# A decoder kernel: one scan input and the key rotation handed from VectorE to GpSimd, and the order of two rotations swapped in the last stage

## The chip, the core and the metric

The kernel runs on one core of a Trainium2 chip. The metric is the device time of one execution in microseconds (us), lower is better. PE is TensorE, DVE is VectorE, ACT is ScalarE, POOL is GpSimd, SP is SyncE, which here only issues DMAs.

## What is computed

The reference is one decoder layer in float32 on 2048 tokens (32 sequences of 64) of width 512: x plus a selective-scan mixer, then x plus cross attention with rotary embedding, then x plus a gated low-rank feed-forward. Cut to the two parts that matter here:

```python
# mixer: 1024 channels, 16 states, for every state n
dA = exp(dt * A[:, n]);  u = dt * x
h  = dA * h + u * B[n]           # scan over the 64 tokens of a sequence
y += h * C[n]
# attention: 32 query heads of 128 in 8 groups; one k and one v for a group
k = k * cos + rotate_half(k) * sin
q = q * cos + rotate_half(q) * sin
o = softmax(mask(q @ k.T / sqrt(128))) @ v
```

## The kernel before, in words

**Blocks and stages.** Tokens go in 4 blocks of 512. `iterations` (L421) runs five rounds: round 0 does the mixer of block 0 alone; rounds 1 to 3, the steady blocks, do the mixer of block i beside the attention of block i-1; round 4, the last stage, does the attention of block 3 alone. Every engine has its own program, a function `one(i, mamba, attn, nxt)` with its order written out by hand, and they meet through semaphores. A `Stage` is a counting semaphore with so many steps for a block. `hold` puts a lone semaphore increment in front of the next instruction.

**Two states at a time.** In a steady block, `steps` (L429) loops over jj (8 pairs); p is 0 or 1. Step (jj, p) handles state 2jj+p of the scan and the q of head pair 2jj+p+2, the scores of pair 2jj+p+1 and the probabilities of pair 2jj+p. A state is done in four chunks c of 128 x 1024 elements (two channel tiles). The buffer `hs` holds one slot for each chunk, `dA` two slots for the decays.

**VectorE** (step, L1252): for chunks 0 and 1 `scan_input` (L1118: hs = u times B, both inputs in SBUF), two `scan`s (L1125), `times_c` (L1133: hs times C), the mask of the scores (L1187), `times_c` of chunk 1, the maximum (L1193); the same for chunks 2 and 3 with the reciprocal (L1197); then `rope_q` (L1148), two products of the q just projected, which lies in PSUM. After it, at p = 0 only, `rope_k` (L1172) rotates the k of the next group: k1 times cos into kT (L1142), kr times sin (L1143), the difference into kT (L1146), all of 128 x 512. k1 holds a k as stored in DRAM, kr the same k with its two halves of partitions swapped.

**GpSimd** (`sum_y`, L701): after each `times_c` it issues a DMA that adds the chunk to y (buffer `xc`, L706). It waits for each such DMA two issues later (`landed`, L696) and then raises `yad`. `yad` is what lets VectorE write the slot again (L1120) and what the gating with silu(z) at the block's end waits for (L1321). In round 0 GpSimd also makes all scan inputs (`feed`, L721, product at L731), because VectorE has only scans there.

**ScalarE** (step, L893): moves transposed probabilities (`evac_pt`, L864), then at p = 1 `turn_k` (L830) copies the halves of kT, swapped, into k2T; then the decays of the next chunks (L888), the exponentials (L853), the move of o (L876) and the normalisation (L861).

**TensorE** (step, L1587): transposes the probabilities (L1537), first half of the output projection (L1576), the scores of the next head pair (L1526 with kT, L1528 with k2T), second half of the output projection, values (L1552), then the q projection (L1496) into the same PSUM banks the scores were read from; at p = 1 the v projection (L1510).

**SyncE's queue** (step, L548): loads wq into slot p of `wa` (L450); at p = 0 it waits for `krdy` and loads the next k, three DMAs (L514, L516); at p = 1 it loads wv (L560); then wo (L458); then, after the four `times_c` of the state, the rows of B and C for the state after next (L567). The k of group 0 is loaded at the end of the round before (L608 to L610).

**The last stage.** q and the output are projected in three passes with split operands. GpSimd makes the high and the low part of wq and wo (L666, L668). ScalarE makes the swapped q (L827, L828). VectorE makes the low part of o (L1247), then `rope_q`, then, at p = 0, `rope_k`; TensorE computes the scores after both halves of the output projection.

## Time and profile before

| what | value |
|---|---|
| median of 3 runs | 2399.12 us |
| fastest and slowest of them | 2396.54 and 2408.8 us |
| span of the profiled execution | 2396.3 us |
| its own time, the run next to that span | 2396.54 us |
| busy: PE | 2107.1 us, 88% |
| busy: DVE | 1786.4 us, 75% |
| busy: ACT | 1059.8 us, 44% |
| busy: POOL | 588.9 us, 25% |
| mean DMA rate | 137 GB/s |

Times in the profile are counted from the start of the span. An engine's busy time leaves out register, branch, semaphore and DMA-issuing instructions. In a timeline, a row is a group of equal instructions: start, duration (of all of them together when there is an "x2"), engine, line, operation, and in brackets how long the engine stood idle before it and what ended that. Instructions of one engine overlap by about 0.08 us, so the distance of two starts is a little less than the duration. The steady blocks' states run from about 520 to 865, from 1058 to 1410 and from 1600 to 1955.

### The profile page before, as it was taken

The numbers are of one execution on the slowest core, as the hardware profiler recorded it, in microseconds if no ns is written. First come the engines' busy times: TensorE is split into PE (matmuls) and PEld (weight loads), VectorE is DVE, ScalarE is ACT, GpSimd is POOL, SyncE is SP. The second block draws the span as 40 slices with busy tenths as digits, with TensorE's granted clock in tenths as the row PEclk, the third lists the DMA queues.
The fourth block names the chain that finished last, engine by engine and source line by source line (L and its number), as shares of the span: only waits on it lengthen the run. The fifth ranks groups of instructions, "written<-read, shape, count | busy, mean of one in ns | idle before, by whom it ended". The sixth has DMA issues, their size and how long they took to land.

```text
span 2396.3 us, 27137 instructions
## 1 busy us (share of the span) xinstructions
PE 2107.1 (88%) x8244; PEld 1194.4 (50%) x8248; DVE 1786.4 (75%) x1801; ACT 1059.8 (44%) x2613; POOL 588.9 (25%) x405
## 2 busy tenths in 40 slices
PE   6877888989999979989999979989999987799987
PEld 2332453445555534445555534445555533577763
DVE  3499994389999975289999985279999984355533
ACT  2544441465565522365665522365655521243330
POOL 0099981001111120001111110001111120566530
PEclk9888999899999989899999989889999999799888
DMA  1468893148888771238888871238888772122210
GB/s 62 166 152 198 213 213 121 54 133 187 181 177 187 166 173 53 72 123 179 176 189 179 181 172 60 72 106 172 176 196 175 171 173 82 65 90 97 88 44 18
DMA packets 110074, 328.98 MB, mean 137 GB/s; under 512 B 12945, under 2 KB 13073, under 8 KB 107569
## 3 DMA queue, kind: packets, MB, share of 16 engines
q0 software_dynamic: 35328, 127.94, 28.7%
q1 hardware_dynamic: 68912, 189.58, 26.3%
q10 hardware_dynamic: 5760, 10.49, 1.2%
q8 instruction: 45, 0.74, 0.1%
q14 instruction: 29, 0.23, 0.0%
HBM read 183.00 MB, written 14.94 MB: 83 GB/s over the span
## 4 chain that ended last, share of the span: by engine, by line
DVE 40%; PE 31%; issue 18%; DMA 5%; ACT 3%; DVEq 1%; POOL 1%; SPq 1%; POOLq 0%; ACTq 0%; PEldq 0%
DVE hs L1130 13%; PE acc L1443 5%; DVE hs L1137 5%; DVE hs L1300 5%; PE pq L1488 4%; DMA xc<-hs 3%; DVE hs L1121 3%; DVE qr L1167 2%; PE pq L1732 2%; PE pq L1496 2%; PE pq L1526 2%; PE acc L1655 2%; PE pk L1732 2%; PE acc L1565 2%; DVE sc L1187 1%
## 5 line engine op out<-in xcount | busy, mean ns | idle before, releaser
L706 POOL DMA_DIRECT2D xc<-hs x192 | 165.8, 866 | 1301.6 <-DVE hs L1137 1263.9
L1130 DVE TENSOR_TENSOR_SCAN hs<-dA,hs 128x1024 f32<-128x1024 f32 x192 | 428.9, 2276 | 0.0
L888 ACT ACTIVATE dA<-dt,aneg 128x504 f32<-128x504 f32 x384 | 253.5, 707 | 250.9 <-DVE hs L1130 250.7
L1496 PE MATMUL pq<-qT,wa 128*128 128x512 f32 x768 | 354.8, 616 | 9.2 <-DVE sc L1187 9.2
L1576 PE MATMUL acc<-wb,oT 128*128 128x512 f32 x768 | 351.7, 602 | 3.6 <-ACT oT L876 3.6
L1137 DVE TENSOR_TENSOR hs<-hs,bc 128x1024 f32<-128x1024 f32 x256 | 307.9, 1205 | 2.2
L853 ACT ACTIVATE pr<-sc,mx 128x64 f32<-128x64 f32 x512 | 170.8, 335 | 247.4 <-DVE mx L1193 247.4
L1443 PE MATMUL acc<-xnT,wa 128*128 128x512 f32 x512 | 232.2, 607 | 11.5 <-PE acc L1443 4.4
L1496 PEld LDWEIGHTS pq<-qT,wa 128*128 128x128 f32 x768 | 146.9, 197 | 183.8 <-issue 173.7
L1121 DVE TENSOR_TENSOR hs<-u,bc 128x1024 f32<-128x1024 f32 x192 | 226.3, 1219 | 8.2 <-ACT xc L976 5.9
L1526 PE MATMUL pq<-kT,qp 128*128 128x64 f32 x1024 | 190.9, 289 | 41.2 <-DVE kT L1146 16.3
L1576 PEld LDWEIGHTS acc<-wb,oT 128*128 128x128 f32 x768 | 141.1, 193 | 147.5 <-issue 143.4
L1526 PEld LDWEIGHTS pq<-kT,qp 128*128 128x128 f32 x1024 | 159.0, 205 | 78.3 <-issue 61.2
L1443 PEld LDWEIGHTS acc<-xnT,wa 128*128 128x128 f32 x512 | 96.4, 193 | 145.5 <-issue 130.5
L1528 PE MATMUL pq<-k2T,qr 128*128 128x64 f32 x768 | 154.4, 284 | 0.0
L1528 PEld LDWEIGHTS pq<-k2T,qr 128*128 128x128 f32 x768 | 122.4, 201 | 0.0
L731 POOL TENSOR_TENSOR qp<-u,bc 128x1024 f32<-128x1024 f32 x32 | 92.9, 2904 | 107.8 <-ACT xc L976 107.6
L1187 DVE COPY_PREDICATED sc<-mask,pq 128x512 f32<-128x512 int32 x64 | 46.7, 729 | 88.3 <-PE pq L1528 45.6
L731 POOL TENSOR_TENSOR qr<-u,bc 128x1024 f32<-128x1024 f32 x32 | 100.2, 3130 | 7.6 <-DVE hs L1300 7.6
L1079 DVE SCALAR_TENSOR_TENSOR xc<-acc,cw,xc 128x504 f32<-128x504 f32 (+2 forms) x96 | 69.9, 734 | 42.1 <-ACT xc L811 39.6
L1510 PEld LDWEIGHTS pk<-wv,ctxT 128*128 128x128 f32 x768 | 87.5, 192 | 27.4 <-issue 26.4
L1510 PE MATMUL pk<-wv,ctxT 128*128 128x128 f32 x768 | 92.0, 278 | 7.7 <-ACT oT L876 7.7
(200 smaller groups left out, 3312.7 us busy)
## 6 DMA issues: line engine op xcount, KB each, us to landing
xc<-hs POOLq DMA_DIRECT2D x240, 512.0 KB, 6.9
bc<-bc_rows SPq DMA_DIRECT2D x64, 512.0 KB, 7.5
wa<-in_wq SPq DMA_DIRECT2D x64, 512.0 KB, 10.2
wb<-in_wo SPq DMA_DIRECT2D x64, 512.0 KB, 5.8
wa<-in_wx SPq DMA_DIRECT2D x16, 512.0 KB, 4.2
wa<-in_wz SPq DMA_DIRECT2D x16, 512.0 KB, 4.9
wb<-in_ow SPq DMA_DIRECT2D x16, 512.0 KB, 7.2
k<-k_rows SPq DMA_DIRECT2D x32, 256.0 KB, 11.1
```

Source lines behind the costliest of these rows:

```text
L731: G.tensor_tensor(inputs[c % 2].rearrange("p (d t) -> p d t", t=T), u[:, 2 * c:2 * c + 2, :], bc[:, p, 0:1, :].to_broadcast([P, 2, T]), AL ...
L853: ins = S.activation(pr[:, b, :], sc[:, b, :], ACT.Exp, bias=mx[:, b:b + 1], accum_out=sm[:, b:b + 1])
L888: ins = S.activation(to[:, :, 1:SEQ], dt[:, s, :].rearrange("p (b t) -> p b t", t=SEQ)[:, :, 1:SEQ], ACT.Exp, scale=aneg[:, s, bass.ds(jj ...
L1121: V.tensor_tensor(hs[:, c, :].rearrange("p (d t) -> p d t", t=T), u[:, 2 * c:2 * c + 2, :], bc[:, p, 0:1, :].to_broadcast([P, 2, T]), ALU. ...
L1130: V.tensor_tensor_scan(out=hs[:, c, :], data0=dA[:, c % 2, :], data1=hs[:, c, :], initial=0.0, op0=ALU.mult, op1=ALU.add).then_inc(scd.sem, 1)
L1137: V.tensor_tensor(h3, h3, bc[:, p, 1:2, :].to_broadcast([P, 2, T]), ALU.mult).then_inc(hcd.sem, 1)
L1443: ins = M.matmul(banks(s % 4), wa4((s // 2) % 2)[:, k, (s % 2) * P:(s % 2 + 1) * P], xnT[:, k, :], start=(k == 0), stop=(k == KE - 1))
L1496: ins = M.matmul(pq[:, h, :], wa4(p)[:, k, h * P:(h + 1) * P], qT[:, k, :], start=(k == 0), stop=(k == KE - 1))
L1510: ins = M.matmul(pk[:, 1, t * D:(t + 1) * D], ctxT[:, k, t * P:(t + 1) * P], wv[:, k, :], start=(k == 0), stop=(k == KE - 1))
L1526: ins = M.matmul(pq[:, 0, seq], qp[:, b, :], kT[:, seq], start=True, stop=not mamba)
L1528: ins = M.matmul(pq[:, 0, seq], q2[:, b, :], k2T[:, seq], start=False, stop=True)
L1576: ins = M.matmul(acc[:, t, :], oT[:, h, t * P:(t + 1) * P], wb2(o % 2)[:, h, :], start=False, stop=(stop and h == 1))
```

## The change

In the steady blocks the scan input of chunk 0 is made by GpSimd (`feed_first`) into a buffer of its own, `uin`, right after the four accumulate issues of the state before; VectorE makes the inputs of chunks 1 to 3. GpSimd also rotates the next k (`rotate_k`), in the state with p = 0, after the issue of chunk 1's accumulate and ahead of chunk 2's. The result stays in k1; ScalarE copies it into kT besides the two swapped copies into k2T. The k of the group after is loaded from SyncE's queue at p = 1, in front of that step's wq, as soon as `k2r` says that k1 was copied; one load for group 1 stands ahead of the steps, and group 0 of the next block comes with the last of these loads. `landed` and `yad` are gone: VectorE waits on the accumulates' own semaphores. `steps` runs the first pair outside the loop on all engines that use it. In the last stage `rope_k` stands ahead of `rope_q`.

```diff
@@ -405,6 +408,10 @@
...
+        def summed(i, c, states):
+            return (i - (c == 0)) * (16 * NS) + 16 * states
         block = ctx.enter_context(nc.Block())
...
         s_hold = sem("held_on_its_own")
@@ -428,7 +435,9 @@
...
-            with eng.Fori(0, NS // 2 - 1) as jj:
+            one(0, 0, False)
+            one(0, 1, False)
+            with eng.Fori(1, NS // 2 - 1) as jj:
                 one(jj, 0, False)
...
             one(NS // 2 - 1, 0, True)
@@ -511,9 +520,10 @@
...
-                    eng.dma_start(k1[:, :], kscr[b, g]).then_inc(s_k1, 16)
+                    at = b * KVH + g
+                    eng.dma_start(k1[:, :], krows[at]).then_inc(s_k1, 16)
                     for h in range(2):
-                        eng.dma_start(kr[h * 64:(h + 1) * 64, :], kscr[b, g, (1 - h) * 64:(2 - h) * 64, :]).then_inc(
+                        eng.dma_start(kr[h * 64:(h + 1) * 64, :], krows[at, (1 - h) * 64:(2 - h) * 64, :]).then_inc(
                             s_kr, 16)
...
                 def load_last_v(g):
@@ -548,13 +558,17 @@
...
                         if not tail:
+                            if mamba and p == 1:
+                                eng.wait_ge(k2r.sem, k2r.upto(blk, 1) + jj)
+                                hold(eng)
+                                load_k(0, blk * KVH + jj + 2)
                             load_wa_j(i, z_uses + 2, jj, p, a["wq"][jj * 2 + (2 + p)])
-                            if p == 0:
+                            if p == 0 and not mamba:
                                 eng.wait_ge(krdy.sem, krdy.upto(blk, 0) + jj)
...
                                 load_k(blk, jj + 1)
-                            elif mamba:
+                            elif p == 1 and mamba:
                                 eng.wait_ge(vd.sem, vd.upto(blk, jj))
...
                                 eng.dma_start(wv[:, :, :], a["wv"][jj + 1]).then_inc(s_wv, 16)
@@ -568,6 +582,9 @@
...
                 if mamba and attn:
+                    eng.wait_ge(k2r.sem, k2r.upto(blk, 0))
+                    hold(eng)
+                    load_k(blk, 1)
                     steps(eng, step)
...
                     for jj in range(NS // 2):
@@ -605,9 +622,7 @@
...
                             eng.wait_ge(s_est[n], 16 * (first_unit[NS] // 2))
-                    eng.wait_ge(krdy.sem, krdy.upto(i, -1))
-                    hold(eng)
-                    load_k(i, 0)
+                        load_k(0, 0)
                     if nxt:
...
                         hold(eng)
@@ -693,22 +708,44 @@
...
-                def landed(jj, p, c):
-                    eng.wait_ge(s_y[c], (i - (c == 0)) * (16 * NS) + jj * 32 + (16 * p + 16))
-                    eng.sem_inc(yad.sem, 1)
-                def sum_y(jj, p, first=False, last=False):
+                def feed_first(jj, p, first=False):
+                    eng.wait_ge(s_bc[p], i * (8 * NS) + jj * 16 + 16)
+                    hold(eng)
+                    if first:
+                        eng.wait_ge(ur.sem, ur.upto(i, 0))
+                    else:
+                        eng.wait_ge(scd.sem, scd.upto(i, NCH * (p - 1)) + jj * (2 * NCH))
+                    hold(eng)
+                    G.tensor_tensor(
+                        uin[:, :].rearrange("p (d t) -> p d t", t=T), u[:, 0:2, :],
+                        bc[:, p, 0:1, :].to_broadcast([P, 2, T]), ALU.mult).then_inc(in0.sem, 1)
+                def sum_y(jj, p, last=False, turn=False):
...
                                     accum_op=ALU.add).then_inc(s_y[c], 16)
-                        if c >= 2:
-                            landed(jj, p, c - 2)
-                        elif not first:
-                            landed(jj - 1 if p == 0 else jj, 1 - p, c + 2)
+                        if turn and c == 1:
+                            rotate_k(jj + 1)
+                    if not last:
+                        feed_first(jj + p, 1 - p)
+                def rotate_k(g):
+                    eng.wait_ge(s_k1, (i - 1) * (16 * KVH) + g * 16 + 16)
+                    hold(eng)
+                    eng.wait_ge(s_kr, (i - 1) * (32 * KVH) + g * 32 + 32)
+                    hold(eng)
+                    G.tensor_tensor(k1[:, :], k1[:, :], cosT[:, :], ALU.mult).then_inc(kt1.sem, 1)
+                    G.tensor_tensor(kr[:, :], kr[:, :], sinT[:, :], ALU.mult).then_inc(kt2.sem, 1)
+                    eng.wait_ge(kt1.sem, kt1.upto(i - 1, 0) + g)
+                    hold(eng)
+                    eng.wait_ge(kt2.sem, kt2.upto(i - 1, 0) + g)
+                    hold(eng)
+                    G.tensor_tensor(k1[:, :], k1[:, :], kr[:, :], ALU.subtract).then_inc(krdy.sem, 1)
@@ -744,27 +781,22 @@
...
                         begin_sum(k, 0)
-                    for c in range(1, NCH):
-                        eng.wait_ge(s_y[c], 16 * NS)
-                    eng.sem_inc(yad.sem, NS * NCH)
                 if mamba and attn:
-                    eng.wait_ge(yad.sem, yad.upto(i, -1))
-                    hold(eng)
+                    feed_first(0, 0, first=True)
                     eng.wait_ge(y0r.sem, y0r.upto(i, NCH - 1))
                     hold(eng)
-                    sum_y(0, 0, first=True)
+                    sum_y(0, 0, turn=True)
                     sum_y(0, 1)
                     with eng.Fori(1, NS // 2 - 1) as jj:
-                        sum_y(jj, 0)
+                        sum_y(jj, 0, turn=True)
                         sum_y(jj, 1)
...
                     sum_y(NS // 2 - 1, 1, last=True)
-                    for c in (2, 3):
-                        landed(NS // 2 - 1, 1, c)
                 if not mamba:
-                    eng.wait_ge(yad.sem, yad.upto(i - 1, NS * NCH - 1))
+                    for c in range(NCH):
+                        eng.wait_ge(s_y[c], summed(i - 1, c, NS))
                     split_wq(0, 0)
...
                     split_wq(0, 1)
@@ -830,8 +862,10 @@
...
                     eng.wait_ge(krdy.sem, krdy.upto(blk, 0) + g)
-                    S.activation(k2T[0:64, :], kT[64:128, :], ACT.Copy)
-                    S.activation(k2T[64:128, :], kT[0:64, :], ACT.Copy).then_inc(k2r.sem, 1)
+                    eng.wait_ge(sd.sem, sd.upto(blk, -1) + g * 2)
+                    S.activation(kT[:, :], k1[:, :], ACT.Copy)
+                    S.activation(k2T[0:64, :], k1[64:128, :], ACT.Copy)
+                    S.activation(k2T[64:128, :], k1[0:64, :], ACT.Copy).then_inc(k2r.sem, 1)
...
                     eng.wait_ge(vd.sem, vd.upto(blk, 0) + g)
@@ -1117,17 +1151,24 @@
...
-                eng.wait_ge(yad.sem, yad.upto(i, NCH * (p - 1) + c) + jj * (2 * NCH))
+                if not (isinstance(jj, int) and jj == 0 and p == 0):
+                    eng.wait_ge(s_y[c], summed(i, c, p) + jj * 32)
                 V.tensor_tensor(
                     hs[:, c, :].rearrange("p (d t) -> p d t", t=T), u[:, 2 * c:2 * c + 2, :],
-                    bc[:, p, 0:1, :].to_broadcast([P, 2, T]), ALU.mult).then_inc(inr.sem, 1)
+                    bc[:, p, 0:1, :].to_broadcast([P, 2, T]), ALU.mult).then_inc(inl.sem, 1)
...
                 at = jj * (2 * NCH)
-                eng.wait_ge(inr.sem, inr.upto(i, NCH * p + c) + at)
+                if c == 0:
+                    if not (isinstance(jj, int) and jj == 0 and p == 0):
+                        eng.wait_ge(s_y[0], summed(i, 0, p) + jj * 32)
+                    eng.wait_ge(in0.sem, in0.upto(i - 1, p) + jj * 2)
+                else:
+                    eng.wait_ge(inl.sem, inl.upto(i - 1, (NCH - 1) * p + c - 1) + jj * (2 * (NCH - 1)))
                 eng.wait_ge(dar.sem, dar.upto(i, NCH * p + c) + at)
-                V.tensor_tensor_scan(out=hs[:, c, :], data0=dA[:, c % 2, :], data1=hs[:, c, :], initial=0.0,
+                V.tensor_tensor_scan(out=hs[:, c, :], data0=dA[:, c % 2, :],
+                                     data1=uin[:, :] if c == 0 else hs[:, c, :], initial=0.0,
                                      op0=ALU.mult, op1=ALU.add).then_inc(scd.sem, 1)
...
             def times_c(i, jj, p, c):
@@ -1173,8 +1214,9 @@
...
-                    eng.wait_ge(sd.sem, sd.upto(blk, -1) + g * 2)
-                    rope(k1[:, :], kr[:, :], kT[:, :], cosT[:, :], sinT[:, :], kt1, kt2, krdy,
+                    if not mamba:
+                        eng.wait_ge(sd.sem, sd.upto(blk, -1) + g * 2)
+                    rope(k1[:, :], kr[:, :], k1[:, :] if mamba else kT[:, :], cosT[:, :], sinT[:, :], kt1, kt2, krdy,
                          lambda s: s.upto(blk, 0) + g)
...
                 def mask_scores(jj, o):
@@ -1256,7 +1298,6 @@
...
                         eng.wait_ge(s_bc[p], i * (8 * NS) + jj * 16 + 16)
-                        scan_input(i, jj, p, 0)
                         scan_input(i, jj, p, 1)
...
                         scan(i, jj, p, 1)
@@ -1283,9 +1324,9 @@
...
                     if attn and not tail:
+                        if not mamba and p == 0:
+                            rope_k(jj + 1)
                         rope_q(jj, p + 2)
-                        if p == 0:
-                            rope_k(jj + 1)
@@ -1318,7 +1359,7 @@
...
                         if attn and s % 2 == 0:
-                            eng.wait_ge(yad.sem, yad.upto(i, (NS - 1) * NCH + s // 2))
+                            eng.wait_ge(s_y[s // 2], summed(i, s // 2, NS))
                         elif s >= 2 and s % 2 == 0:
...
                         elif not attn and s == 0:
@@ -1516,7 +1557,6 @@
...
                         eng.wait_ge(q2r.sem, q2r.upto(blk, o) + jj * 2)
-                        eng.wait_ge(krdy.sem, krdy.upto(blk, o // 2) + jj)
                         eng.wait_ge(k2r.sem, k2r.upto(blk, o // 2) + jj)
...
                         eng.wait_ge(qrdy.sem, qrdy.upto(0, o) + jj * 2)
```

## Rows read from the trace of the kernel before

**Rows 1.** The page of the kernel before: its first line.
```profile
span 2396.3 us, 27137 instructions
```

**Rows 2.** Windows, 524 to 698: us; busy PE, PEld, DVE, ACT, POOL; clock; DMA.
```profile
524.00:698.00 174.00, 163.88 (x751) 96.39 (x753) 173.58 (x145) 101.20 (x292) 27.60 (x32) 0.99 0.81 175
```

**Rows 3.** VectorE timeline, two states: start, us, engine, line, operation [idle before].
```profile
1191.54 1.22 DVE L1166 TENSOR_TENSOR qp<-pq,cosT 128x1024 f32<-128x1024 f32 x1
...
1193.80 2.35 DVE L1121 TENSOR_TENSOR hs<-u,bc 128x1024 f32<-128x1024 f32 x2
...
1201.57 0.73 DVE L1187 COPY_PREDICATED sc<-mask,pq 128x512 f32<-128x512 int32 x1
...
1215.15 0.68 DVE L1142 TENSOR_TENSOR kT<-k,cosT 128x512 f32<-128x512 f32 x1
...
1217.14 2.35 DVE L1121 TENSOR_TENSOR hs<-u,bc 128x1024 f32<-128x1024 f32 x2
...
1238.49 2.35 DVE L1121 TENSOR_TENSOR hs<-u,bc 128x1024 f32<-128x1024 f32 x2
```

**Rows 4.** Timeline, TensorE, the same two states.
```profile
1200.59 0.39 PE L1528 MATMUL pq<-k2T,qr 128*128 128x64 f32 x2
...
1214.07 0.65 PE L1537 MATMUL pk<-ident,pr 128*128 128x128 f32 x4 [1.44 <-ACT pr L861]
...
1218.67 0.41 PE L1526 MATMUL pq<-kT,qp 128*128 128x64 f32 x2 [0.52 <-ACT k2T L834]
...
1226.94 7.13 PE L1496 MATMUL pq<-qT,wa 128*128 128x512 f32 x16
```

**Rows 5.** Timeline, ScalarE, the same stretch.
```profile
1214.76 0.60 ACT L867 ACTIVATE pz<-pk 128x512 f32<-128x512 f32 x1 [0.75 <-PE pk L1537]
1217.26 0.63 ACT L833 ACTIVATE k2T<-kT 64x512 f32<-64x512 f32 x1 [1.90 <-DVE kT L1146]
```

**Rows 6.** GpSimd timeline: a four-column operation, and an accumulate of a steady block.
```profile
908.69 1.04 POOL L658 TENSOR_TENSOR rs<-ve,mhalf 128x4 f32<-128x4 f32 x1 [12.18 <-DVE ve L1056]
...
1192.19 0.86 POOL L706 DMA_DIRECT2D xc<-hs  x1 [0.34 <-issue]
```

**Rows 7.** Timeline, the SyncE queue's DMA issues.
```profile
1193.65 0.83 SPq L514 DMA_DIRECT2D k<-k_rows  x1
1194.67 1.35 SPq L516 DMA_DIRECT2D kr<-k_rows  x2
...
1213.84 0.34 SPq L450 DMA_DIRECT2D wa<-in_wq  x1
```

**Rows 8.** DMA issues from 1015 to 1330: count, KB each, median us to landing.
```profile
wa<-in_wq SPq DMA_DIRECT2D x13, 512.0 KB, 10.7
...
wa<-in_wz SPq DMA_DIRECT2D x3, 512.0 KB, 3.6
```

**Rows 9.** Timeline, block 0, with a VectorE product beside GpSimd's.
```profile
204.33 0.87 POOL L718 DMA_DIRECT2D xc<-hs  x1
...
204.41 1.22 DVE L1137 TENSOR_TENSOR hs<-hs,bc 128x1024 f32<-128x1024 f32 x1
...
204.92 2.92 POOL L731 TENSOR_TENSOR qp<-u,bc 128x1024 f32<-128x1024 f32 x1
```

**Rows 10.** Line 731 in block 0: count, ns min/median/max.
```profile
L731 POOL TENSOR_TENSOR qp<-u,bc x32: 2343/2916/3287, 123.6 to 343.7; 128x1024 f32<-128x1024 f32 x32
```

**Rows 11.** Timeline of the last stage, two places.
```profile
2068.61 2.34 POOL L668 TENSOR_TENSOR wq_lo<-wa,wq_hi 128x1024 fp32r<-128x1024 f32 x1
2068.81 3.21 DVE L1143 TENSOR_TENSOR qr<-qr,sinT 128x1024 f32<-128x1024 f32 x1
...
2150.98 2.40 POOL L668 TENSOR_TENSOR wq_lo<-wa,wq_hi 128x1024 fp32r<-128x1024 f32 x1
...
2153.32 1.23 DVE L1142 TENSOR_TENSOR qp<-pq,cosT 128x1024 f32<-128x1024 f32 x1 [2.20 <-ACT qr L828]
...
2159.79 0.41 PE L1526 MATMUL pq<-kT,qp 128*128 128x64 f32 x2 [2.44 <-DVE kT L1146]
```

9 lines of the change are left out of this document (6 added, 3 removed).

## The prediction, made before the changed kernel ran

> **What bounds the kernel now.** I read the page first: the span is 2396.3 us [rows 1]. The windows by stretch come next. In the steady blocks VectorE is busy 173.6 of 174 us and TensorE 163.9 [rows 2]: VectorE sets the pace, TensorE is 6% behind it. Then the timeline of VectorE over two states, a pair. Its inputs for chunks 0 and 1 start at 1193.80 and again at 1238.49 [rows 3], so a pair takes 44.69 us, and no row between them shows idle time. TensorE's only larger gaps in that pair are 1.44 and 0.52 us [rows 4], so its own work is some 42.1 us (163.9 of 174) to 42.7 (without the two gaps). A change that frees VectorE can win at most about 2.3 us a pair before TensorE becomes the bound. There are 7 pairs with a key rotation in each of 3 steady blocks: 21. GpSimd is busy 27.6 us of 174 [rows 2], which looks like room; whether it is depends on whether both engines can work at once, so I read block 0 and the last stage, where they do.
>
> **Do they run side by side?** In the last stage VectorE's product of qr and sinT, both in SBUF, takes 3.21 us; it began 0.20 us after a GpSimd product of 2.34 us, and ends 1.07 us after it [rows 11]. Its normal time is about 1.2 us (its partner at 1191.54 took 1.22 [rows 3]). So it stood still until GpSimd was done. The other way round, in block 0, GpSimd's product at 204.92 takes 2.92 us where the fastest of its kind takes 2.34, beside a VectorE product of two SBUF inputs that ended 0.71 us into it [rows 9, 10]. Whoever comes second waits. rope_q, whose q lies in PSUM, runs its full speed beside GpSimd (1.23 us at 2153.32, the first 0.06 us of it under GpSimd's product [rows 11]; a weak row).
> The Trainium skill, "SBUF — State Buffer", section "Who interferes with whom", says the same and more: a VectorE instruction with two SBUF inputs and a GpSimd instruction that reads SBUF exclude each other for a whole instruction. By that rule the scans, whose two inputs both lie in SBUF here, would stop GpSimd too, and the sum would be the one I forecast. No row of the kernel before has a GpSimd product beside such a scan.
>
> **Step 1, the scan input of chunk 0.** VectorE loses one of two instructions that take 2.35 us together: 1.13 us a state by distance of starts. GpSimd takes it over at 2.34 us [rows 10]. It stands behind chunk 3's accumulate, which was issued at 1192.19, 0.65 us after rope_q began at 1191.54 [rows 3, 6]. In block 0 a product starts 0.59 us after an accumulate's issue [rows 9]; with 0.1 for the longer waits it starts 1.35 us after rope_q's start and ends at 3.7. rope_q covers 2.26 us of that (1191.54 to 1193.80). The input of chunk 1 (1.13) then waits for GpSimd and ends at 4.85; the first scan starts there. Before, it started at 2.26 + 2.27 = 4.53. So a state is 0.3 us slower, a pair 0.6. Bounds: if nothing collides, the scan starts when GpSimd is done, at 3.7, and a pair gains 1.6; if the product came 1 us later than I have it, a pair loses 2.6. The input before the block's first state is hidden behind softplus (gain 1.1 a block), while between the two states of the last pair there is no rope_q: the scan starts at about 3.75 instead of 2.27 (loss 1.5), and 0.3 comes on entering it. Together 0.7 a block, 2 us.
>
> **Step 2, the rotation of k.** VectorE loses three instructions, 1215.15 to 1217.14 [rows 3]: 2.0 us a pair. GpSimd gets three products of 512 columns. No row has that size. From below it is half of 2.34, 1.17 us; from above, a product of four columns takes 1.04 us [rows 6], and on a line from there to 2.34 one of 512 takes 1.69. That short one raises to a power, so I take the lower end, of which, by the blocked row (the 3.21 us ended 1.07 after GpSimd), about 1.03 shuts out VectorE. They are queued behind chunk 1's accumulate and fall on two inputs, two scans and two products with C, all with two SBUF inputs; the one gap of another kind ahead, the maximum, is over by then. I take all three as exclusive: 3.1 us. Bounds: 0 (GpSimd works beside the scans) and 3 x 1.69 = 5.1. Should GpSimd instead starve until rope_q, chunk 2's and 3's accumulates and the next scan input, all queued behind the rotation, come late, and the first scan with them; I get about the same loss (some 3.5 us), so the choice of order decides little.
>
> **Step 3, loads and copies.** At p = 1 the queue now waits for k2r before it loads k and then wq. Probabilities of that step are turned at 1214.07, ScalarE moves them from 1214.76 to 1215.36 [rows 4, 5], then come three copies of 0.63: k2r is up 3.2 us after 1214.07. The three k DMAs take 2.4 us to issue (1193.65 to 1196.02 [rows 7]), so wq goes out at +5.7 us instead of at 1213.84, before +0. TensorE wants it at 1226.94, which is +12.9, or +12.4 once the 0.52 us wait is gone [rows 4]. That leaves 6.7 us to land. Loads of wq take a median of 10.7 us, behind a crowd of others; a lone one of the same size takes 3.6 [rows 8]. So wq is between 3.1 us early and 4.0 late. The crowd (accumulates of chunks 2 and 3, rows of B and C) is partly gone by then, but k's 512 KB are ahead in the same queue: I take 1.5 late. Would it show? The scores are ready at 1200.98 and VectorE masks them at 1201.57 [rows 3, 4]: only 0.6 us of slack, and I count half of the lateness, 0.8 us a pair, for the bound 0 to 2.5. wv and wo behind it have more time. The third copy on ScalarE (0.63) lies beside TensorE's output projection; ScalarE is busy 101 of 174 us [rows 2]. Direct waits instead of `yad` save VectorE nothing where it does not idle.
>
> **Step 4, the last stage.** TensorE waits 2.44 us for kT in each of 7 pairs [rows 11]. Rotated first, k would fill the 2.20 us in which VectorE waits for ScalarE's swapped q (until 2153.32). But GpSimd's product at 2150.98 ends at 2153.38 just there, and k's first product has two SBUF inputs: it waits for it. Then 2.0 us of k and 3.6 of q end near 2159.1, against 2159.7 now. Gain 0.6 a pair; bounds 0 and 2.4. I take 4 us in all.
>
> **Sum.** A pair: +0.6 - 2.0 + 3.1 + 0.8 = +2.5 us; 21 pairs, +52.5. Edges +2, last stage -4. Total +50.5 on the profiled span of 2396.3: 2446.8. The median of the three runs is 2.8 above that span, so I say 2449 us.
>
> **The rivals.**
> Rival A, it gets faster: GpSimd's rotation runs beside the scans, since the only scans seen beside it (block 0) have their decays in PSUM and prove nothing. Then a rotation costs 0 to 1.0 us, a pair is +0.6 - 2.0 + 0.5 = -0.9 us, and wq comes in time. 21 pairs -19, edges +2, last stage -4: -21, 2378 us. It decides where the rotation costs VectorE under 1.4 us a pair. For it: GpSimd is 84% idle. Against it: rows 11.
> Rival B, the late wq is the new bound: the rotation is free as in A, but wq lands 2.5 us late and TensorE, with 42.4 + 2.5 us a pair, passes it on: -0.9 + 2.5 = +1.6 a pair, +34 less 2: 2431 us. For it: 10.7 us against 6.7. Against it: the lone load of 3.6.
> Rival C, no change: the rotation costs one collision (1.0) and wq 0.5 us: about -0.4 + 0.5 a pair, +2 with -2 at the ends: 2399 us. Here the work has moved and nothing is won, because what left VectorE comes back as waiting.
>
> **How the numbers follow.** A measurement of this kernel can tell 0.5%, 12 us. My case, exclusion with the scans too: 0.55. A: 0.2. B: 0.1. C: 0.15. So faster 0.2, same 0.15, slower 0.65. The range: the top takes the rotation at its upper end, +4.5 a pair, +94 less 2, 2491, of which I leave out the last 6: 2485. The bottom goes to 2374, a little under A's value, since A's better part (a pair at its limit of -2.3) is a small chance.
>
> **What would show it.** In the changed profile: GpSimd's product right after chunk 3's accumulate, about 2.3 us long, and an input of chunk 1 on VectorE that takes some 2.5 instead of 1.2 us, or scans idle before them, released by GpSimd. GpSimd's three products of the rotation some 1.2 to 1.7 us long when alone, stretched when they meet VectorE; VectorE's inputs, scans or products with C near them stretched by about 1 us each in the states with p = 0, and unstretched elsewhere. A pair of 47 us, in two unequal states. wq at p = 1 issued after the k loads, and a TensorE wait on it of 0 to 4 us. In the last stage, the first product of k stretched by GpSimd's. I am wrong if the scans keep 2.28 us with a GpSimd product beside them, if the pair is shorter than 44.7 us, or if TensorE's q projection at p = 1 idles for over 3 us.

## The result, and the profile after

The changed kernel takes 2450.31 us (median of 4 runs, 2448.99 to 2451.62), the kernel before on the same chip 2400.13: a ratio of 1.0205, 95% interval 1.0184 to 1.0226. The forecast was 2449. The profiled execution has a span of 2446.9 us against 2396.3 [rows 1], so +50.6 where the sum said +50.5. A total this close invites the question whether its terms were right, and not all of them were.

The page of the changed kernel: the span, and the busy time of the engines.

```profile
span 2446.9 us, 26799 instructions
PE 2124.8 (87%) x8248; PEld 1211.0 (49%) x8248; DVE 1848.4 (76%) x1690; ACT 1051.3 (43%) x2619; POOL 866.1 (35%) x516
```

VectorE has 111 instructions fewer (1801 before) and is busy 62 us longer. Work has left it, and what is left takes longer. The windows of the changed kernel over 180 us of its first steady block say the same, against [rows 2]: GpSimd's share went from 27.6 us of 174 to this, and VectorE is as full as before.

```profile
530.00:710.00 180.00, 164.27 (x761) 99.16 (x760) 178.68 (x123) 97.12 (x278) 74.63 (x50) 0.97 0.77 171
```

The timeline of VectorE, from the q rotation of a state with p = 1 to the one of the next state, and the mask after it; against [rows 3].

```profile
1216.25 1.21 DVE L1207 TENSOR_TENSOR qp<-pq,cosT 128x1024 f32<-128x1024 f32 x1
...
1218.51 2.73 DVE L1156 TENSOR_TENSOR hs<-u,bc 128x1024 f32<-128x1024 f32 x1
1221.17 2.28 DVE L1170 TENSOR_TENSOR_SCAN hs<-dA,uin 128x1024 f32<-128x1024 f32 x1
...
1226.70 0.74 DVE L1229 COPY_PREDICATED sc<-mask,pq 128x512 f32<-128x512 int32 x1
...
1229.05 3.42 DVE L1156 TENSOR_TENSOR hs<-u,bc 128x1024 f32<-128x1024 f32 x2
1232.39 6.56 DVE L1170 TENSOR_TENSOR_SCAN hs<-dA,hs 128x1024 f32<-128x1024 f32 x2
...
1251.86 0.74 DVE L1229 COPY_PREDICATED sc<-mask,pq 128x512 f32<-128x512 int32 x1 [0.17 <-PE pq L1568]
```

And GpSimd in the same stretch.

```profile
1217.47 2.69 POOL L720 TENSOR_TENSOR uin<-u,bc 128x1024 f32<-128x1024 f32 x1
...
1229.70 1.69 POOL L742 TENSOR_TENSOR k<-k,cosT 128x512 f32<-128x512 f32 x1
1231.35 2.24 POOL L743 TENSOR_TENSOR kr<-kr,sinT 128x512 f32<-128x512 f32 x1
1233.77 3.04 POOL L748 TENSOR_TENSOR k<-k,kr 128x512 f32<-128x512 f32 x1 [0.18 <-POOL kr L743]
```

Read the two together. The input of chunk 1 takes 2.73 us because GpSimd's product, begun at 1217.47, runs until 1220.16; 4.92 us after rope_q's start the first scan begins (forecast 4.85, before 4.53). The two inputs at 1229.05 take 3.42 where two take 2.35 [rows 3], and the two scans 6.56. One undisturbed scan takes 2.28 (at 1221.17), two take 4.47. The scans do meet GpSimd, and both sides are held up in turn: GpSimd's products of one size take 1.69, 2.24 and 3.04 us.

From mask to mask a pair took 44.69 us before. After the change the first two or three pairs of a block take 46.5 and the rest, 14 of 21, 47.8. Summed over the 21 pairs this is +54.2 us. From a block's last mask to the next block's first it is 3.6 us less in all, and the last stage takes what it took. Those 3.6 us are not shown to be a gain: between its blocks the kernel with the last stage's order alone (the third experiment), whose code there is that of the kernel before, is 4.3 us shorter than the kernel before.

TensorE shows what the settled pairs have more than the first ones. ScalarE's decays of the next chunk and the normalisation behind them, then TensorE's timeline, and the windows (us; busy PE, PEld, DVE, ACT, POOL; granted clock; DMA), of the changed kernel in the same pair; against [rows 4].

```profile
1239.09 1.32 ACT L922 ACTIVATE dA<-dt,aneg 128x504 f32<-128x504 f32 x2 [0.92 <-DVE hs L1170]
1240.32 2.00 ACT L895 ACTIVATE pr<-pr,sm 128x64 f32<-128x64 f32 x8
...
1242.37 0.66 PE L1577 MATMUL pk<-ident,pr 128*128 128x128 f32 x4 [4.22 <-ACT pr L895]
1242.87 5.30 PE L1616 MATMUL acc<-wb,oT 128*128 128x512 f32 x8
1248.00 0.33 PE L1566 MATMUL pq<-kT,qp 128*128 128x64 f32 x2
```

```profile
1242.00:1244.00 2.00, 1.63 (x6) 1.03 (x7) 2.00 (x3) 1.25 (x4) 2.00 (x2) 0.78 1.10 195
1244.00:1246.00 2.00, 2.00 (x3) 0.67 (x2) 2.00 (x1) 1.44 (x3) 1.10 (x1) 0.50 0.91 168
1246.00:1248.00 2.00, 2.00 (x6) 0.91 (x5) 2.00 (x2) 0.00 (x0) 0.00 (x0) 0.87 1.08 260
```

The stretched scans make the decays, and behind them ScalarE's normalisation, late. TensorE idles 4.22 us before the transposes where it idled 1.44 [rows 4]. Then it runs at the lower of its two clocks (0.50, 1.2 GHz) for a while: from the transposes to the scores it takes 5.63 us, against 4.60 before, of which 0.52 were a wait [rows 4]. VectorE then waits for the scores, 0.17 us at 1251.86 and 0.79 at the other step's mask, at 1274.47. So in the settled pairs it is TensorE that sets the length, and VectorE has some 1 us to spare.

### The profile page after: what moved, and what is told of

It reads as the page before. It is cut to its first block and busy times, and to the rows that moved or that the text cites. A ratio compares the mean times of both kernels' runs of the same rounds, so it can differ in the third digit from the quotient of the medians.

```text
span 2446.9 us, 26799 instructions
## 1 busy us (share of the span) xinstructions
PE 2124.8 (87%) x8248; PEld 1211.0 (49%) x8248; DVE 1848.4 (76%) x1690; ACT 1051.3 (43%) x2619; POOL 866.1 (35%) x516
## 5 line engine op out<-in xcount | busy, mean ns | idle before, releaser
L1616 PE MATMUL acc<-wb,oT 128*128 128x512 f32 x768 | 376.8, 638 | 3.6 <-ACT oT L910 3.6
L1170 DVE TENSOR_TENSOR_SCAN hs<-dA,hs 128x1024 f32<-128x1024 f32 x144 | 359.3, 2521 | 0.0
L1178 DVE TENSOR_TENSOR hs<-hs,bc 128x1024 f32<-128x1024 f32 x256 | 320.9, 1256 | 2.2
L1156 DVE TENSOR_TENSOR hs<-u,bc 128x1024 f32<-128x1024 f32 x144 | 247.4, 1745 | 4.8 <-ACT xc L1010 4.8
L720 POOL TENSOR_TENSOR uin<-u,bc 128x1024 f32<-128x1024 f32 x48 | 128.3, 2674 | 346.3 <-DVE u L1150 346.3
L1616 PEld LDWEIGHTS acc<-wb,oT 128*128 128x128 f32 x768 | 151.6, 208 | 163.5 <-issue 159.4
L1577 PE MATMUL pk<-ident,pr 128*128 128x128 f32 x256 | 46.9, 314 | 115.8 <-ACT pr L895 105.3
L1170 DVE TENSOR_TENSOR_SCAN hs<-dA,uin 128x1024 f32<-128x1024 f32 x48 | 109.3, 2278 | 8.5 <-POOL uin L720 5.8
```

The lines of the kernel that those rows point to most:

```text
L1156: V.tensor_tensor(hs[:, c, :].rearrange("p (d t) -> p d t", t=T), u[:, 2 * c:2 * c + 2, :], bc[:, p, 0:1, :].to_broadcast([P, 2, T]), ALU. ...
L1170: V.tensor_tensor_scan(out=hs[:, c, :], data0=dA[:, c % 2, :], data1=uin[:, :] if c == 0 else hs[:, c, :], initial=0.0, op0=ALU.mult, op1= ...
L1178: V.tensor_tensor(h3, h3, bc[:, p, 1:2, :].to_broadcast([P, 2, T]), ALU.mult).then_inc(hcd.sem, 1)
L1616: ins = M.matmul(acc[:, t, :], oT[:, h, t * P:(t + 1) * P], wb2(o % 2)[:, h, :], start=False, stop=(stop and h == 1))
```

## The experiments

Times are medians, each ratio is against the kernel before on the same chip, with its 95% interval. Against the changed kernel they are compared by these medians: the four groups' kernels before took 2399.83 to 2401.08.

### The parts alone

The first undoes the rotation on GpSimd, and keeps the new loads and the copies; the second undoes the feed; the third has the last stage's order alone, in the kernel before.

```diff
 # the changed kernel, rotation back on VectorE
-                        if turn and c == 1:
-                            rotate_k(jj + 1)
...
                         rope_q(jj, p + 2)
+                        if mamba and p == 0:
+                            rope_k(jj + 1)
```

> The changed kernel with the rotation of k back on VectorE (behind rope_q, at p = 0), everything else as changed. Theory, exclusion of products with two SBUF inputs: a pair is 44.7 + 2 x 0.4 = 45.5 us, since the only thing left is GpSimd's input for chunk 0, which holds up chunk 1's input on VectorE (2.7 us instead of 1.2). The stretched scans (6.56 us for two instead of 4.47) are gone, and TensorE no longer idles 4 us before it transposes the probabilities. Total about +17 us over the kernel before: 2417. Rival, the input is a gain and all of the loss lies in the rotation: chunk 0's input saves 1.1 us a state, a pair is 42.5 to 43.5 us, total 2360 to 2385.

```diff
 # the changed kernel, chunk 0's input back on VectorE
-                    if not last:
-                        feed_first(jj + p, 1 - p)
...
+                        V.tensor_tensor(uin[:, :].rearrange("p (d t) -> p d t", t=T), u[:, 0:2, :], ...)
                         scan_input(i, jj, p, 1)
```

> The changed kernel with chunk 0's input back on VectorE (into uin), the rotation still on GpSimd. Theory, exclusion: a pair is the changed kernel's 47.8 less 2 x 0.4 = 47.0 us, total 2450 - 16 = 2434; the scans beside the rotation stay stretched by about 1 us each. Rival, the two products of GpSimd only hurt together (queueing behind each other): this one falls to the kernel before or below, 2400 or less, as VectorE loses 2.0 us a pair.

```diff
 # the kernel before
+                        if not mamba and p == 0:
+                            rope_k(jj + 1)
                         rope_q(jj, p + 2)
-                        if p == 0:
+                        if mamba and p == 0:
                             rope_k(jj + 1)
```

> The kernel before with the order of the two rotations swapped in the last stage alone. Theory after reading the changed profile: no gain, 2400, because k's first product waits 2.2 us for GpSimd's and q's last one is stretched from 1.2 to 2.0 us by the next GpSimd instruction. Rival, the prediction's term: -4 us, 2396. Rival, the full wait of TensorE for kT goes: -17 us, 2383.

Measured: 2513.93 us (1.0474, 1.0457 to 1.0492) for the first, a miss by nearly 100 us; 2444.87 (1.0187, 1.0169 to 1.0205) for the second, 11 over its theory; 2396.14 (0.9994, 0.9978 to 1.001) for the third. The third interval runs from 5 us less to 2 us more: it excludes the gain of 17, but neither no gain nor the forecast's 4 us. The rotation without the feed has the same settled pair of 47.78 us as the changed kernel. Most of what the feed no longer costs VectorE there comes back as waiting at the two masks, 0.98 and 0.57 us instead of 0.79 and 0.17, so beside the rotation the feed costs 5 us in all. Without the rotation the feed is worse than both together. As that run kept the three copies, I repeated it with the k path of the kernel before. Beside the feed it still has the direct waits, the first pair outside the loop and the last stage's order; the next run has these too, and is within 14 us of the kernel before.

```diff
 # the kernel before, with GpSimd's feed and direct waits
                         G.dma_start(xc[:, 2 * c:2 * c + 2, :], ..., accum_op=ALU.add).then_inc(s_y[c], 16)
+                    if not last:
+                        feed_first(jj + p, 1 - p)
```

> The feed alone, with the k path of the kernel before: k loaded, rotated by VectorE behind rope_q into kT and copied twice, as before. GpSimd makes chunk 0's scan input behind chunk 3's accumulate issue, and the yad counter is gone. The last stage's order is the changed kernel's, which by the run that had it alone is worth nothing. Theory (step 1 of the prediction: 0.3 us a state, 0.6 a pair, seen on VectorE as chunk 1's input stretched to 2.7 us and the first scan starting 0.3 us later than two products would): 0.4 to 0.8 us a pair, 2405 to 2420 us. Rival, that the feed is a gain once the k path is left alone (VectorE has one input of 1.2 us less to make for each state, and chunk 1's input hides the feed's): 1 us a pair less, 2375 to 2390 us. That the first isolate (2514 us) was the feed's own price, rather than that of the late rotation with three copies, would show here as over 2450 us.

Measured: 2494.39 us (1.0379, 1.0347 to 1.0411). Again over 2450, so it is the feed's own price when VectorE keeps the rotation, a case that I had put down as the sign of something else. VectorE, TensorE and the windows of this kernel in a long pair of 50.1 us:

```profile
1215.20 1.99 DVE L1174 TENSOR_TENSOR kT<-k,cosT 128x512 f32<-128x512 f32 x1
```

```profile
1213.93 0.66 PE L1570 MATMUL pk<-ident,pr 128*128 128x128 f32 x4 [1.04 <-ACT pr L886]
...
1220.04 0.41 PE L1559 MATMUL pq<-kT,qp 128*128 128x64 f32 x2 [2.02 <-ACT k2T L859]
```

```profile
1220.00:1222.00 2.00, 1.96 (x13) 2.00 (x13) 2.00 (x2) 0.00 (x0) 0.00 (x0) 0.70 0.99 225
1222.00:1224.00 2.00, 2.00 (x11) 2.00 (x11) 2.00 (x1) 1.32 (x2) 0.00 (x0) 0.50 1.03 296
```

The feed, begun at 1213.96, leaves rope_q alone and stops the first product of k: 1.99 us for 0.68 [rows 3]. So k2T is up late and TensorE waits 2.02 us for it where it waited 0.52 [rows 4]. The clock falls to 0.50: from 1220.04 the scores take 6.1 us where 3.6 is normal, and the half of the output projection behind them 6.08 where 3.65 is. TensorE is busy from there on, and VectorE waits for it at both masks (1.35 and 2.12 us) and at the next rope_q (2.48 us). One product held up for 1.3 us costs a pair 3.8 to 5.8 us, most of it through the clock. That is read from the rows: no run filled TensorE's wait in this kernel.

### The place in the queue

If that is so, the feed one place further forward in GpSimd's queue, ahead of chunk 3's accumulate, lies under rope_q and costs little.

```diff
 # the kernel above
+                        if c == 2 and not last:
+                            feed_first(jj + p, 1 - p)
-                    if not last:
-                        feed_first(jj + p, 1 - p)
```

> The same with the feed issued between chunk 2's and chunk 3's accumulate, so that its product can start while VectorE's times_c of chunk 3 and rope_q run, where the products read q from PSUM. Theory: the first scan of a state comes 0.8 us sooner than before, in both states of a pair: 44.7 - 1.6 = 43.1 us a pair, above TensorE's own 42.4, so 2399 - 1.6 x 21 = 2366 us. Rival: chunk 3's accumulate is issued some 1.8 us later and lands up to 14 us after its issue, so that the input of chunk 3 waits for it in each state: 1 to 1.8 us a state back, 2400 to 2440 us. Second rival: the product still collides with VectorE's (rope_q's last product, which reads two SBUF tiles), 0.5 us a state back, about 2385 us.

Measured: 2414.75 us (1.0061, 1.0035 to 1.0088). One place in the queue gives back 80 of the 93 us. Three rows of its VectorE timeline show what is left:

```profile
1210.89 0.74 DVE L1219 COPY_PREDICATED sc<-mask,pq 128x512 f32<-128x512 int32 x1 [0.82 <-PE pq L1561]
...
1215.57 1.23 DVE L1147 TENSOR_TENSOR hs<-u,bc 128x1024 f32<-128x1024 f32 x1 [1.11 <-DMA xc<-hs]
...
1248.20 1.53 DVE L1147 TENSOR_TENSOR hs<-u,bc 128x1024 f32<-128x1024 f32 x1
```

The collision is down to 0.3 us, but chunk 3's accumulate lands late and its input waits 1.11 us, the first rival. And the mask waits 0.82 us for the scores, with the granted clock at 1.00 in all of this pair: VectorE gets there sooner than before, and TensorE, which had 0.6 us of slack at the mask in the kernel before, is now late. Pairs go from 43.96 to 47.8 us; in nine of the 21 the clock falls and an output projection takes 4.6 to 6.05 us instead of 3.6, seven times behind an idle of 2.01 to 2.85 us before the transposes.

### Is it sharing, or the place?

A fourth product of 512 columns behind GpSimd's three, and, as its control, a fill of the same columns, which reads nothing. Both write where the feed writes later, and both are waited for before the next accumulate is issued.

```diff
 # the changed kernel, at the end of rotate_k; the control has the second line
+                    G.tensor_tensor(uin[:, 0:T], cosT[:, :], sinT[:, :], ALU.mult).then_inc(extra.sem, 1)
+                    G.memset(uin[:, 0:T], 0.0).then_inc(extra.sem, 1)
...
+                    eng.wait_ge(extra.sem, extra.upto(i - 1, -1) + g)
```

> The changed kernel with a fourth 512-column product by GpSimd in each pair, behind the rotation's three (cos times sin into a part of the scan input tile that the feed overwrites; the output stays as it was). If GpSimd's products and VectorE's two-input SBUF operations exclude each other, as the prediction had it, the scans of the second half lengthen by one more product, 1.0 to 1.3 us a pair: 2450 + 21 to 27 = 2471 to 2477 us, more if the clock falls further. If GpSimd had been working beside VectorE and the loss came from elsewhere (loads, copies, waits), nothing: 2447 to 2454 us.

> The control to the run with the extra product: in the same place GpSimd fills the same 512 columns with a constant, which reads nothing. If what costs is the place in GpSimd's queue (chunk 2's and 3's accumulate issued later), this costs as much as the product did. If it is the sharing of reads with VectorE, it costs nothing or little: 2447 to 2456 us. Both theories of the extra product are read against this one.

Measured: 2472.94 us (1.0309, 1.0263 to 1.0355; runs from 2465.3 to 2484.7) with the product, 2457.41 (1.0234, 1.0199 to 1.0269) with the fill, 7 us over the changed kernel and 1 over what I expected. The timeline of VectorE and GpSimd in the second steady block, first with the product:

```profile
1190.57 6.56 DVE L1173 TENSOR_TENSOR_SCAN hs<-dA,hs 128x1024 f32<-128x1024 f32 x2
...
1194.95 3.25 POOL L750 TENSOR_TENSOR uin<-cosT,sinT 128x512 f32<-128x512 f32 x1
...
1197.05 2.22 DVE L1181 TENSOR_TENSOR hs<-hs,bc 128x1024 f32<-128x1024 f32 x1
```

then with the fill:

```profile
1185.84 6.56 DVE L1173 TENSOR_TENSOR_SCAN hs<-dA,hs 128x1024 f32<-128x1024 f32 x2
...
1190.20 0.52 POOL L750 MEMSET uin<- 128x512 f32 x1
...
1192.33 1.19 DVE L1181 TENSOR_TENSOR hs<-hs,bc 128x1024 f32<-128x1024 f32 x1
```

The fourth product stretches one more VectorE instruction, 2.22 for 1.19 us: 1.03, the share that the prediction took from the last stage. The fill, beside the same scans, stretches nothing. In this block most settled pairs take 48.7 us or more with the product and 47.8 with the fill. The Trainium skill, "SBUF — State Buffer", section "Who interferes with whom", has both: a VectorE instruction with two SBUF inputs contends with a GpSimd instruction that reads SBUF, not with one that only writes. By that rule a scan is such an instruction, and the traces of both runs agree.

The total of the run with the product is not this 1.03 times 21, though, and that it fell into the expected range is partly luck. In the first and third blocks the fourth product comes late enough to lie beside rope_q. There it takes 2.26 us and stretches nothing, but the accumulates and the feed queue behind it, and the first scan waits for the feed:

```profile
639.42 2.29 DVE L1173 TENSOR_TENSOR_SCAN hs<-dA,uin 128x1024 f32<-128x1024 f32 x1 [2.72 <-POOL uin L721]
```

Nearly all of these pairs take 47.8 us, as the changed kernel's settled ones do. So the rows of the second block show the sharing; the 15.5 us between the two runs are sharing and place together, since a product also holds GpSimd's queue for longer than a fill (0.52 us).

### The late load

```diff
 # the changed kernel
                         if not tail:
+                            load_wa_j(i, z_uses + 2, jj, p, a["wq"][jj * 2 + (2 + p)])
                             if mamba and p == 1:
...
-                            load_wa_j(i, z_uses + 2, jj, p, a["wq"][jj * 2 + (2 + p)])
```

> The changed kernel with wq loaded ahead of the wait for k2r and of k at p = 1. Theory: no change, 2450, because wq lands in 5 to 7 us and the q projection at p = 1 does not wait for it; VectorE's waits of 0.2 and 0.8 us a pair at the mask come from TensorE standing idle 4.2 us for the late normalisation and then running 2 to 5 us at the lower clock. Rival, the prediction's term: the late wq costs 0.8 us a pair, so it falls by 17 us to 2433.

Measured: 2452.33 us (1.0214, 1.0196 to 1.0233), no change. The load was late in the queue, as forecast (issued 6.65 us after the transposes), but in the settled pairs nobody waited. In the whole profile of the changed kernel TensorE waits for wq twice, 1.29 and 1.22 us, once each in the first two blocks; pulled forward, the same two waits are 0.74 and 0.73. DMA issues of the changed kernel from 1030 to 1350, against [rows 8], and SyncE's issue:

```profile
wa<-in_wq SPq DMA_DIRECT2D x12, 512.0 KB, 6.1
```

```profile
1249.02 0.38 SPq L459 DMA_DIRECT2D wa<-in_wq  x1
```

With the loads moved apart, wq lands in a median of 6.1 us instead of 10.7, and TensorE's projection at 1256.19 finds it there. With the load pulled forward again the median is 10.5.

### The idle and the clock

Here TensorE gets something to do while it waits for the probabilities: matmuls into the bank that the transposes overwrite, once ScalarE has read that bank out.

```diff
 # the changed kernel, turn_probs
-                    eng.wait_ge(prdy.sem, prdy.upto(blk, p) + jj * 2)
                     eng.wait_ge(evacuated.sem, evacuated.upto(o_blk, p - 1) + jj * 2)
+                    if mamba and p == 0 and not (isinstance(jj, int) and jj == 0):
+                        for k in range(8):
+                            M.matmul(pk[:, p, :], ident[:, :], qT[:, k % KE, :], start=True, stop=True)
+                    eng.wait_ge(prdy.sem, prdy.upto(blk, p) + jj * 2)
```

> The changed kernel, but before the transposes of the first step of each pair, where TensorE waits 4.22 us for the normalised probabilities, it does eight matmuls of 512 columns into the bank that the transposes are about to overwrite (3.4 us at the full clock; they wait for the evacuation of that bank, which ends 4.2 us before the transposes). No result changes. In the changed kernel the output projection behind that idle takes 5.30 us instead of 3.60, at a granted clock of 0.50 in 1244 to 1246. Theory: the idle time is what takes the clock down, and the slow half of that step is part of the loss. With the stretch filled, the transposes to the scores take 4.1 us instead of 5.6; the scores come 1.5 us sooner, but VectorE waits only 0.17 + 0.79 us a pair for them, so the pair goes from 47.78 to about 46.8 and the time to 2450 - 21 x 0.96 = 2430 us. Rival: the clock has nothing to do with the idle, or the pair is set by VectorE with the rotation alone: 2447 to 2453 us. Should the filler come too late to end before the probabilities are there, slower than 2453.

Measured: 2602.64 us (1.0831, 1.0789 to 1.0872). The wrong step, and twice the length that I had counted: at p = 0 TensorE has no idle time there, and eight matmuls, sixteen records, took 7.03 us. The other step, p = 1, with four of them:

```diff
+                    if mamba and p == 1:
+                        for k in range(4):
...
```

> The filled idle again, in the right place. The first try had it a step too early, where TensorE does not wait, and counted a matmul of 512 columns as 0.43 us, which is one of its two records: eight of them took 7.03 us. Here the changed kernel does four (3.5 us) in the second step of each pair, behind the evacuation of the bank and before the transposes that wait 4.22 us. Theory: the clock falls because of that idle; filled, the transposes to the scores take 4.1 us instead of 5.6, the mask waits (0.17 + 0.79 us a pair) go, and the pair is set by VectorE and the rotation: about 46.8 us for 47.78, 2450 - 21 x 0.96 = 2430 us. That would split the loss of 3.1 us a pair into 2.1 for the shared port and 1.0 for the clock. Rival: the clock falls as before or does not matter: 2447 to 2453 us.

Measured: 2434.58 us (1.0144, 1.0114 to 1.0174), 15.7 less than the changed kernel. TensorE, then VectorE:

```profile
1236.63 3.67 PE L1576 MATMUL pk<-qT,ident 128*128 128x512 f32 x8 [0.15 <-PE pq L1537]
1240.32 0.66 PE L1580 MATMUL pk<-ident,pr 128*128 128x128 f32 x4
1240.81 3.60 PE L1619 MATMUL acc<-wb,oT 128*128 128x512 f32 x8
1244.24 0.33 PE L1566 MATMUL pq<-kT,qp 128*128 128x64 f32 x2
```

```profile
1225.84 0.73 DVE L1229 COPY_PREDICATED sc<-mask,pq 128x512 f32<-128x512 int32 x1
...
1230.45 5.50 DVE L1170 TENSOR_TENSOR_SCAN hs<-dA,hs 128x1024 f32<-128x1024 f32 x2
1235.87 2.22 DVE L1178 TENSOR_TENSOR hs<-hs,bc 128x1024 f32<-128x1024 f32 x1
...
1238.13 2.17 DVE L1178 TENSOR_TENSOR hs<-hs,bc 128x1024 f32<-128x1024 f32 x1
```

The projection is back at 3.60, the scores come 3.9 us after the transposes instead of 5.6, only one mask still waits (0.55 us), and nearly all pairs take 46.5. So the slow clock is a cause, not a companion: filling the idle gives back 16 of the 54 us that the blocks lost. (Up to 2 of them may be something else: in the 14 settled pairs GpSimd's products also met VectorE in another order, which is worth 0.13 us a pair; see the last section.) The other 38 are 21 pairs of 46.53 - 44.69 = 1.84 us, and here VectorE's rows give them: the first scan 0.4 us later in each of two states, +0.8; rope_k gone, -2.0; scans 5.50 for 4.47 and two products with C 2.22 and 2.17 for 1.2, +3.04. With TensorE early, the late wq begins to show: it waits for wq nine times, 0.2 to 2.3 us. Only one of these waits reaches a mask, and that pair takes 47.2.

### Two candidates

With the feed undone, the rotation moved behind chunk 3's accumulate, under rope_q:

```diff
 # the changed kernel without the feed
-                        if turn and c == 1:
+                        if turn and c == NCH - 1:
                             rotate_k(jj + 1)
```

> A candidate: the changed kernel without the feed (VectorE makes all inputs), and with GpSimd's rotation of the next k behind chunk 3's accumulate issue, so that its three products (3.1 us) lie beside rope_q (2.35 us on VectorE, which reads q from PSUM and was not stretched by a GpSimd product in any run) instead of beside the scans of the second half. Theory: VectorE loses rope_k's 2.05 us a pair and pays back what reaches beyond rope_q, 0.7 to 1.3 us on the next input: a pair of 43.4 to 44.0 us against 44.7, so 2400 - 21 x (0.7 to 1.3) = 2373 to 2385 us; k2T is then ready 5.6 us after rope_q's start, before it was 6.0. Rival: products and rope_q exclude each other too (both read a cosine or sine tile from SBUF): nothing gained, 2395 to 2405 us. Second rival: TensorE waits longer for k2T than the 0.52 us of before and its clock falls: over 2420 us.

Measured: 2516.5 us (1.0486, 1.0459 to 1.0513), the second rival. GpSimd and TensorE:

```profile
1218.71 1.60 POOL L740 TENSOR_TENSOR k<-k,cosT 128x512 f32<-128x512 f32 x1
1219.96 1.58 POOL L741 TENSOR_TENSOR kr<-kr,sinT 128x512 f32<-128x512 f32 x1
1221.72 2.03 POOL L746 TENSOR_TENSOR k<-k,kr 128x512 f32<-128x512 f32 x1 [0.18 <-POOL kr L741]
```

```profile
1225.86 0.69 PE L1566 MATMUL pq<-kT,qp 128*128 128x64 f32 x2 [3.10 <-ACT k2T L865]
```

I had priced the three products at 3.1 us, which is what they take from VectorE. They take GpSimd 5.0 (1218.71 to 1223.75), and three copies follow. So the scores start 8.2 us after rope_q did (1217.67), where I had k2T at 5.6. TensorE waits 3.10 us for it, and its scores take 0.63 to 0.69 a group of two instead of 0.39. On VectorE the next two inputs are stretched to 2.69 and 2.28 us, 2.6 us together, where I had 0.7 to 1.3.

The second candidate is the early feed with two matmuls in its idle:

> A candidate: the kernel with the early feed and the k path of the kernel before (2414.75 us), whose pairs go from 43.96 to 47.8 us, with two such matmuls (1.75 us) in the idle of 1.6 to 2.6 us before the transposes of the second step. Theory: its long pairs are those in which the clock fell behind an idle of 2.5 us or more (output projection 5.29 us instead of 3.60) or in which chunk 3's accumulate landed 1.1 to 1.35 us late. Without the falls the mean pair goes from 45.3 to about 44.6: 2398 to 2404 us, no gain on the kernel before. If the falls had also caused the late landings, all pairs at 44.0: 2385 us, which would beat both. Rival: the landings alone set the long pairs: 2412 to 2418 us.

Measured: 2413.67 us (1.0076, 1.0047 to 1.0105), as without them, the rival. Most pairs take 44.6 to 45.6. The clock falls in two pairs instead of nine, behind waits of 1.51 and 0.85 us for k2T, and these are the two long ones, 49.1 and 48.6 us. As the time has not changed, the falls before the transposes were not what kept this version behind. The late landings stay (0.3 to 1.5 us a pair), and so does the wait of 0.82 us at one mask of most pairs: TensorE, which here also does the 1.95 us of added matmuls, is as much the bound as the landings are. How much each costs was not separated. No version is faster than the kernel before.

## Why the prediction was right, step by step

**Exclusion of scans and GpSimd's products**, the case it bet on: right. Rival A had a rotation at 0 to 1.0 us. It is 3.17 us in the pair shown (1.08 on the inputs, 2.09 on the scans) and 3.04 with the filled idle; the forecast had 3.1. The duration that it put on a GpSimd product of 512 columns, 1.17 us, was too low: the shortest seen is 1.57 (beside rope_q), and beside the scans they take 1.69 to 4.97. What they take from VectorE is 1.0 us each all the same. So the size came out right although its working did not hold: it read the rule as shutting VectorE out for nearly the whole of a GpSimd product, and the rows show about 1 us for each, however long the product lasts. That part is luck. Rival B's wait for wq formed twice, at 1.2 to 1.3 us, and set no pair's length; rival C's single collision was three.

**Step 1, the feed**: 0.4 us a state instead of 0.3, so +0.8 a pair. It starts 1.2 us after rope_q (forecast 1.35) but takes 2.69 us, where the fastest row of block 0 gave 2.34. But its real price depends on what is behind rope_q. The prediction costed it with the rotation already gone from VectorE. With rope_k still there it costs 93 us, because then it meets the one product on which TensorE waits.

**Step 3, the late wq**: the term of 0.8 us a pair was right in size and wrong in cause. The load landed in a median of 6.1 us, not in the 8.2 I had taken, and pulling it forward changed nothing. That the sizes agree is luck. What costs 16.2 / 21 = 0.8 us a pair is that TensorE idles longer before the transposes and its clock falls. No step of the prediction followed the stretched scans through the decays and the normalisation to TensorE, though [rows 4] had the 1.44 us wait on just that.

**Step 4, the last stage**: forecast -4 us. From its first mask to its last the stage takes 258.4 us before and after, and 259.0 in the kernel with this order alone; the interval of that kernel's time holds both 0 and -4. The timeline of the changed kernel, GpSimd, VectorE, TensorE, against [rows 11]:

```profile
2201.33 2.40 POOL L683 TENSOR_TENSOR wq_lo<-wa,wq_hi 128x1024 fp32r<-128x1024 f32 x1
2201.39 2.89 DVE L1183 TENSOR_TENSOR kT<-k,cosT 128x512 f32<-128x512 f32 x1
...
2207.92 2.77 POOL L681 TENSOR_SCALAR wo_hi<-wb 128x1024 fp32r<-128x1024 f32 x1 [4.19 <-PE acc L1605]
2208.05 1.99 DVE L1187 TENSOR_TENSOR qp<-qp,qr 128x1024 f32<-128x1024 f32 x1
...
2210.09 2.00 PE L1566 MATMUL pq<-kT,qp 128*128 128x64 f32 x16 [2.36 <-DVE qp L1187]
```

The first collision is as forecast: k's product waits for the low part of wq. The second is not: the last product of q takes 1.99 us for 1.22 beside the split of wo. That 0.8 is the gain of 0.6 a pair. TensorE waits 2.36 us where it waited 2.44. The sign of it stood in the trace of the kernel before, where the product that came last was k's:

```profile
2157.54 3.29 POOL L666 TENSOR_SCALAR wo_hi<-wb 128x1024 fp32r<-128x1024 f32 x1 [4.16 <-PE acc L1565]
2158.31 1.34 DVE L1146 TENSOR_TENSOR kT<-kT,kr 128x512 f32<-128x512 f32 x1
```

Its 1.34 us for 0.69 is the same collision, which the new order hands to q. And there is a third: in four pairs VectorE's normalisation takes 2.8 us for 0.69 beside a split of wq, where in the kernel before one takes 2.66 and one 1.63, and TensorE waits 0.5 us for the low part of o behind it.

**Sum.** Forecast +52.5, +2 and -4. Measured: +54.2 in the pairs (38 from the collisions less what was taken off VectorE, 16 from the clock), -3.6 between the blocks, 0 in the last stage. The edges and the last stage were off by 5.6 and 4 us with opposite signs, and the edges' 3.6 are no more than two kernels with equal code there differ by. So the agreement to 0.1 us is luck. The 2.0 and that the scans are held up too are not: without the collisions with inputs, scans and products with C a pair would have been shorter than before, not longer.

**Do parts add?** By the medians the feed alone is +93, the rotation alone +44, the order alone -5 with an interval that holds zero, all three +50. The feed's 93 need rope_k on VectorE, and the rotation takes it away. What the feed then still costs VectorE, 0.8 us a pair, falls mostly into time in which VectorE would have waited for TensorE.

## What to carry to other kernels

Before work is handed to an idle engine, look at what reads memory beside it: here each GpSimd product took over a microsecond from VectorE, and three products of 0.7 us each came back as 3.1. Then follow the delay to TensorE, since a wait there that grows by 1.5 to 2.8 us, as here, can be charged a second time through the clock. And try a helper's product at another place in its queue before judging it: one place was worth 80 us.

## What the runs showed that was not expected

- TensorE's clock came down to 0.50 behind idles of 4.22 and 3.10 us, in the kernel with the early feed behind some of 2.01 to 2.85 but not behind 2.26 and 2.27 (and twice in a pair whose idles were 1.52 and 0.82, and 0.70 and 0.90), and with the feed alone behind one of 2.02. The 3.10 and the 2.02 each followed one of 1.04 in the same step. In the first pairs of the changed kernel's three blocks it stayed up behind 2.50, 2.82 and 2.69 us, and in the kernel with the extra product behind some of 3.4, so the length of one idle does not decide alone. In the kernel before, with 1.44 and 0.52, it stays at 1.00. Matmuls without use in the idle were worth 16 us.
- The same three GpSimd products behind the same accumulates meet VectorE in two ways that repeat pair by pair. In the changed kernel's 14 settled pairs, as from 1229.70, they alternate with its inputs and scans (1.69, 2.24, 3.04 us). In its seven first pairs, and in all but one of the kernel with the filled idle, the first gets in only after a whole run of VectorE's instructions (4.97, 3.25, 2.03 us). Why one or the other sets in was not found. What VectorE loses is nearly the same in both (0.13 us apart), but it loses it in other places: in the first way all 3.17 us fall on the inputs and scans that the decays wait for, in the second only 1.03, the rest on the products with C.
- In the last stage GpSimd's `TENSOR_SCALAR` of 2.77 us held up VectorE's product for 0.8 us, not until its end, while its `TENSOR_TENSOR` of 2.40 us, of two inputs, held it to its end. That was not tried further.
